# A 16-unit transformer kernel: when v and decayed k are split and spilled, and when the second down tile is scaled

## The edit

- In SyncE's program the decayed k of unit k is spilled at the end of its own stage `ahead(k)`, and no longer behind the spill of v in the next one.
- In the mixed slots ScalarE and GpSimd split decayed k and v of unit 14 + s at the end of slot s, and no longer in the slot behind it. VectorE masks the first scores of unit 1 already in slot 0, and the third pair of tiles before `out_sum(s, 0)`.
- In the full slots VectorE scales both down tiles at the end of the slot, and takes the statistics of the second one after `product(v, 0)` of the next slot. ScalarE normalises that tile after `silu(v, 1)`, and GpSimd takes its inverse deviation and its final sum one step later too.
- ScalarE runs one SiLU of one column before its first other activation.

```diff
--- before.py
+++ after.py
@@ -393,13 +393,13 @@
                     load_x(k + 3)
                 if k:
                     spill_v(k - 1)
-                    spill_kd(k - 1)
                     if 3 <= k + 2 < 12:
                         load_piece(k + 2)
                 spill_q(k)
                 spill_k(k)
                 if k + 2 < units:
                     turn_x(k + 2)
+                spill_kd(k)
                 if k == 0:
                     sp.dma_start(bo[:, :], b_out).then_inc(wout_in, 16)
                     for dst, src in ((mask[:, :, :], mask_c), (decay_q[:, :], decay_q_c), (lam[:, :], lam_c)):
@@ -427,7 +427,8 @@
                 attends = s < units
                 if n <= units:
                     spill_v(n - 1)
-                    spill_kd(n - 1)
+                    if s:
+                        spill_kd(n - 1)
                 if v >= 1:
                     store(v - 1, 0)
                 if 2 <= s + 1 < units:
@@ -572,6 +573,8 @@
             act.dma_start(gs_t[:, :], gate_s).then_inc(scl_in, 16)
             act.dma_start(us_t[:, :], up_s).then_inc(scl_in, 16)
             act.dma_start(ds_t[:, :], down_s).then_inc(scl_in, 16)
+            act.wait_ge(eps_d, 3)
+            nc.scalar.activation(small[:, 63:64], eps_t[:, 0, 0:1], ACT.Silu)
             x_normalise(0)
             x_hi(0)
             act.wait_ge(w_scale_d, 1)
@@ -603,10 +606,9 @@
 
             def early(s):
                 n, u = s + LEAD, s - 1
-                v_hi(n - 1)
+                if s == 0:
+                    v_hi(n - 1)
                 probs_hi(s, 0, 0)
-                if s:
-                    kd_hi(n - 1)
                 state_hi(s, 0)
                 q_hi(n, 0)
                 probs_hi(s, 0, 1)
@@ -623,25 +625,24 @@
                     x1_hi(u, 1)
                 probs_hi(s, 1, 1)
                 state_hi(s, 1)
+                kd_hi(n)
+                v_hi(n)
                 o_hi(s)
 
             def slot(s):
                 n, u, v = s + LEAD, s - 1, s - 2
                 attends, projects = s < units, u < units
-                if n == units:
-                    v_hi(n - 1)
-                    kd_hi(n - 1)
                 if attends:
                     probs_hi(s, 0, 0)
                 silu(v, 0)
                 if attends:
                     state_hi(s, 0)
+                h_hi(v, 0)
+                if attends:
+                    probs_hi(s, 0, 1)
+                silu(v, 1)
                 if v >= 1:
                     y2_normalise(v - 1, 1)
-                h_hi(v, 0)
-                if attends:
-                    probs_hi(s, 0, 1)
-                silu(v, 1)
                 h_hi(v, 1)
                 if projects:
                     y_normalise(u, 0)
@@ -1041,10 +1042,9 @@
             def early(s):
                 n, u = s + LEAD, s - 1
                 state_decay(s, 0)
-                v_lo(n - 1)
+                if s == 0:
+                    v_lo(n - 1)
                 probs_lo(s, 0, 0)
-                if s:
-                    kd_lo(n - 1)
                 q_lo(n, 0)
                 probs_lo(s, 0, 1)
                 q_lo(n, 1)
@@ -1062,24 +1062,23 @@
                     for t in range(T):
                         x1_lo(u, t)
                 probs_lo(s, 1, 1)
+                kd_lo(n)
+                v_lo(n)
 
             def slot(s):
                 n, u, v = s + LEAD, s - 1, s - 2
                 attends, projects = s < units, u < units
                 if attends:
                     state_decay(s, 0)
-                if n == units:
-                    v_lo(n - 1)
-                    kd_lo(n - 1)
                 if attends:
                     probs_lo(s, 0, 0)
+                h_lo(v, 0)
                 if v >= 1:
                     inverse_std_of(LN_Y2, v - 1, 1)
-                h_lo(v, 0)
+                if attends:
+                    probs_lo(s, 0, 1)
                 if v >= 1:
                     final(v - 1, 1)
-                if attends:
-                    probs_lo(s, 0, 1)
                 h_lo(v, 1)
                 if projects:
                     inverse_std_of(LN_Y, u, 0)
@@ -1424,7 +1423,8 @@
 
             def early(s):
                 n, u = s + LEAD, s - 1
-                masked(s, 0, 0)
+                if s == 0:
+                    masked(s, 0, 0)
                 carry_and_state(s, 0)
                 masked(s, 0, 1)
                 state_lo(s, 0)
@@ -1432,8 +1432,8 @@
                     for t in range(T):
                         y_moments(u, t)
                 k_lo(n, 2)
+                masked(s, 1, 0)
                 out_sum(s, 0)
-                masked(s, 1, 0)
                 if u >= 0:
                     x1_moments(u, 0)
                     x1_moments(u, 1)
@@ -1443,6 +1443,8 @@
                 carry_and_state(s, 1)
                 v_sum(n, 1)
                 state_lo(s, 1)
+                if s == 0:
+                    masked(s + 1, 0, 0)
                 o_max(s, 0)
                 out_sum(s, 1)
                 o_max(s, 1)
@@ -1452,14 +1454,12 @@
             def slot(s):
                 u, v = s - 1, s - 2
                 attends, projects = s < units, u < units
-                if v >= 1:
-                    y2_scale(v - 1, 1)
                 if attends:
                     masked(s, 0, 0)
                     carry_and_state(s, 0)
+                product(v, 0)
                 if v >= 1:
                     y2_moments(v - 1, 1)
-                product(v, 0)
                 if attends:
                     state_lo(s, 0)
                     masked(s, 0, 1)
@@ -1490,6 +1490,8 @@
                     state_lo(s, 1)
                     o_lo(s)
                 y2_scale(v, 0)
+                if v < units - 1:
+                    y2_scale(v, 1)
                 y2_moments(v, 0)
 
             for s in range(units + 2):
```

More of the change, by code:

```diff
@@ L638, in slot @@
                     state_hi(s, 0)
-                if v >= 1:
-                    y2_normalise(v - 1, 1)
                 h_hi(v, 0)
@@ L644, in slot @@
                 silu(v, 1)
+                if v >= 1:
+                    y2_normalise(v - 1, 1)
                 h_hi(v, 1)
```

## The program it belongs to

```python
def attn(x):                                  # x: 4 x 1024 x 512
    q, k, v = split(x @ w_qkv.T + b_qkv)      # 16 heads of 32
    # for every chunk of 128 tokens, S carried on:
    inter = (q * decay_q) @ S
    intra = ((q @ k.T) * dmask) @ v
    S = lam_c * S + (k * decay_k).T @ v
    return (inter + intra) @ w_out.T + b_out

def ffn(x):                                   # weights rounded to float8_e4m3fn
    h = silu((x @ gate_w) * gate_scale) * ((x @ up_w) * up_scale)
    return (h @ down_w) * down_scale

x = x + layernorm(attn(layernorm(x)))
x = x + layernorm(ffn(layernorm(x)))
```

## The kernel as it stood

| what | value |
|---|---|
| time, median of 3 runs | 999.03 us (996.81 to 999.39) |
| the profiled execution's own time | 997.04 us |
| its span | 995.2 us |
| TensorE, matmuls busy | 942.1 us (95%) |
| VectorE busy | 690.7 us (69%) |
| ScalarE busy | 506.0 us (51%) |
| GpSimd busy | 686.8 us (69%) |
| low half of decayed k (L964, GpSimd), mean of one | 1,276 ns, 32 of them |
| low half of scores (L989, GpSimd), mean of one | 1,162 ns, 128 of them |

### Profiler output for the unedited kernel

How to read it: one execution, slowest core, us unless ns; L and a number is a source line. 1 busy time by engine, 2 the same in 40 slices (tenths; PEclk the granted TensorE clock), 3 DMA queues, 4 the chain that set the end, 5 groups by cost and what they waited for, 6 DMA issues and landing times.

```text
span 995.2 us, 21723 instructions
## 1 busy us (share of the span) xinstructions
PE 942.1 (95%) x8362; PEld 698.2 (70%) x8362; DVE 690.7 (69%) x1355; ACT 506.0 (51%) x985; POOL 686.8 (69%) x837
## 2 busy tenths in 40 slices
PE   1999999999786999999999999999999999999996
PEld 1777777786565867777776777767677776777764
DVE  7998999885588766667666666767667676766322
ACT  3656565554555645446463545645445464544522
POOL 2799898886666857658595675848568584765733
PEclk9999999999899999999999999999999999999998
DMA  9699899989759956838386582947748395522110
GB/s 345 192 276 257 234 276 301 267 229 274 209 126 217 200 113 137 171 80 191 86 167 125 134 179 56 198 97 153 152 103 191 64 181 113 133 64 44 34 32 22
DMA packets 297640, 159.86 MB, mean 161 GB/s; under 512 B 141632, under 2 KB 272832, under 8 KB 297408
## 3 DMA queue, kind: packets, MB, share of 16 engines
q1 hardware_dynamic: 296672, 157.86, 66.5%
q10 hardware_dynamic: 864, 0.61, 0.2%
HBM read 82.93 MB, written 41.94 MB: 125 GB/s over the span
## 4 chain that ended last, share of the span: by engine, by line
PE 62%; DVE 12%; POOL 9%; issue 5%; DMA 5%; SPq 5%; ACT 3%; POOLq 0%; DVEq 0%; ACTq 0%
PE bank L825 25%; PE bank L843 15%; PE att L802 8%; PE bank L718 3%; DMA dram_kd<-kd_hl 3%; PE att L718 2%; DVE stats L1244 2%; PE bank L733 2%; POOL rstd L930 2%; POOL vv L973 2%; PE att L788 2%; DVE state L1304 2%; POOL kd_hl L964 1%; POOL rstd L934 1%; PE bank L746 1%
## 5 line engine op out<-in xcount | busy, mean ns | idle before, releaser
L825 PE MATMUL bank<-f_pool,up_q 128*128 128x256 f16 x1536 | 183.5, 273 | 5.9 <-DVE w_pool L1375 5.9
L825 PE MATMUL bank<-f_pool,gate_q 128*128 128x256 f16 x1536 | 183.4, 273 | 3.2 <-ACT w_pool L560 3.0
L843 PE MATMUL bank<-down_q,w_pool 128*128 128x512 f16 x768 | 168.3, 379 | 0.0
L825 PEld LDWEIGHTS bank<-f_pool,up_q 128*128 128x128 f16 x1536 | 149.2, 98 | 26.6 <-DVE w_pool L1375 9.5
L1375 DVE SCALAR_TENSOR_TENSOR w_pool<-bank,us_t,w_pool 128x256 f32<-128x256 f32 x192 | 84.1, 479 | 116.3 <-PE bank L825 82.6
L825 PEld LDWEIGHTS bank<-f_pool,gate_q 128*128 128x128 f16 x1536 | 146.8, 98 | 24.3 <-ACT w_pool L560 4.5
L989 POOL TENSOR_TENSOR att_pool<-p,att_pool 128x512 f16<-128x512 f32 x128 | 145.9, 1162 | 11.8 <-ACT att_pool L514 11.8
L927 POOL TENSOR_TENSOR rstd<-mv,eps_t 128x1 f32<-128x1 f32 (+1 forms) x112 | 30.7, 274 | 170.2 <-DVE mv L1247 169.2
L1003 POOL TENSOR_TENSOR w_pool<-w_pool 128x512 f16<-128x512 f32 x96 | 111.4, 1163 | 38.7 <-ACT w_pool L566 38.7
L843 PEld LDWEIGHTS bank<-down_q,w_pool 128*128 128x128 f16 x768 | 74.1, 98 | 86.9
L458 ACT ACTIVATE w_pool<-w_pool,rstd 128x512 f32<-128x512 f32 x32 | 26.0, 813 | 149.5 <-POOL rstd L934 149.5
(11 more groups left out here) (139 smaller groups left out, 1776.6 us busy)
## 6 DMA issues: line engine op xcount, KB each, us to landing
xr<-in_x SPq DMA_DIRECT2D x32, 512.0 KB, 4.5
dram_qk<-qk_hl SPq DMA_DIRECT2D x64, 256.0 KB, 5.0
att_pool<-dram_qk SPq DMA_DIRECT2D x64, 256.0 KB, 5.3
f_pool<-dram_qk SPq DMA_DIRECT2D x64, 256.0 KB, 5.3
dram_v<-vv SPq DMA_DIRECT2D x32, 256.0 KB, 3.0
dram_kd<-kd_hl SPq DMA_DIRECT2D x32, 256.0 KB, 3.7
qn_pool<-dram_qk SPq DMA_DIRECT2D x32, 256.0 KB, 6.4
out_x<-w_pool SPq DMA_DIRECT2D x32, 256.0 KB, 2.2
```

What stands on the lines that cost most here:

```text
L825: ins = nc.tensor.matmul(b[:, j * TOK:(j + 1) * TOK], w[:, k, o * P:(o + 1) * P], x1_hl[:, v % 2, part, k], start=(k == 0 and part == 0), ...
L843: ins = nc.tensor.matmul((b_gate, b_up)[t][:, :], h_hl[:, part, k, t * P:(t + 1) * P], down_q[:, k], start=(k == 0 and part == 0), stop=(k ...
```

## Measured

The edit hardly moved the run time (-0.27%).

| what | before | after |
|---|---|---|
| median of 19 runs each | 996.96 us (994.99 to 1001.0) | 995.01 us (994.01 to 995.88) |
| ratio, 95% interval | | 0.9973 (0.9965 to 0.9982) |
| the profiled execution's own time, its span | 997.04 us, 995.2 us | 995.7 us, 993.9 us |
| TensorE busy | 942.1 us | 946.5 us |

The account below looks back on a forecast made before the run. The prediction took TensorE to set the end almost everywhere (busy 942.1 of 995.2 us). Its terms, 5.2 + 1.5 + 3.2 + 2.5 + 5 = 17.4 us, less 4, left 13.4 below 999.0: 985.5 us, range 980 to 992.

Parts of the forecast that it names:

- four gaps of TensorE: Waits before the q copies, the attention product, the first SiLU and the full slots' product: 5.2, 3.2, 2.5 and 5 us.
- the clock: Around the q-copy gap and in the second mixed slot, granted clock 0.76 and 0.94; fewer gaps may return 1.5 us.
- the largest but one: Full slots: second down tile's statistics precede the product TensorE awaits, 5.9 us in 13 waits; product first wins about 5.
- The spill of decayed k: Last stage ahead of the mixed slots: spilled in its own stage, it lands early and closes TensorE's gap of 5.2 us.
- The late x: Risk in the 14 first stages: waiting for decayed k delays the x load, 1.3 us each, 18 us, ending at 1,003.
- The splits at the end of the mixed slots: Second mixed slot: four GpSimd splits of v and k moved into idle time release TensorE's 3.2 us before the attention product.
- took 4 us off its sum: Deduction of 4 us: masking the next unit's scores first delays the output projection, and other TensorE waits sit close behind.
- The first SiLU: It comes behind ScalarE's copies of v and k and its table load; TensorE waits 2.8 us, about 2.5 go.

## Review

### Why the prediction was wrong

The prediction added up five terms: four gaps of TensorE and the clock. One gap's term held, two gave nothing that can be told, the largest but one had the wrong sign, and the clock's is not settled.

**The main cause of the small gain: in the full slots the scaling of the second down tile was put ahead of the first tile's statistics.** The step of the prediction that failed is this: in the full slots TensorE waits for a product of VectorE (5.9 us in 13 waits), the statistics of the second down tile stand ahead of that product, and "with the product first, about 5 us go". It priced the order at one place on VectorE, and didn't follow what the other end of the same edit pushes back. The full slots' part alone made the kernel slower, from 996.7 to 1002.3 us, and taking it back out of the changed kernel gave 990.3 instead of 995.0 us. So this term cost 4.7 to 5.6 us where it was to win 5, which is about 10 of the 11 us that are missing. VectorE at the start of a full slot, before (start, length in us, engine, line, operation, output and inputs, how many; in brackets the idle time before it and what ended it):

```profile
616.50 0.69 DVE L1384 TENSOR_TENSOR w_pool<-bank,ds_t 128x512 f32<-128x512 f32 x1 [4.12 <-PE bank L843]
617.22 0.69 DVE L1244 BATCH_NORM_STATS2 stats<-w_pool 128x6 f32<-128x512 f32 x1
...
622.05 1.19 DVE L1304 TENSOR_TENSOR state<-bank,state_d 32x128 f32<-32x128 f32 x4 [1.54 <-issue]
623.27 0.69 DVE L1244 BATCH_NORM_STATS2 stats<-w_pool 128x6 f32<-128x512 f32 x1
624.00 0.18 DVE L1247 BATCH_NORM_AGGREGATE mv<-stats 128x2 f32<-128x6 f32 x1
624.21 0.88 DVE L1375 SCALAR_TENSOR_TENSOR w_pool<-bank,us_t,w_pool 128x256 f32<-128x256 f32 x2
```

And the same stretch after:

```profile
612.15 0.69 DVE L1383 TENSOR_TENSOR w_pool<-bank,ds_t 128x512 f32<-128x512 f32 x1 [4.12 <-PE bank L844]
613.01 0.69 DVE L1383 TENSOR_TENSOR w_pool<-bank,ds_t 128x512 f32<-128x512 f32 x1 [0.17 <-PE bank L844]
613.62 0.68 DVE L1243 BATCH_NORM_STATS2 stats<-w_pool 128x6 f32<-128x512 f32 x1
...
618.44 1.19 DVE L1303 TENSOR_TENSOR state<-bank,state_d 32x128 f32<-32x128 f32 x4 [2.13 <-issue]
619.66 0.88 DVE L1374 SCALAR_TENSOR_TENSOR w_pool<-bank,us_t,w_pool 128x256 f32<-128x256 f32 x2
620.45 0.68 DVE L1243 BATCH_NORM_STATS2 stats<-w_pool 128x6 f32<-128x512 f32 x1
```

From the first scaling to the first statistics it is 0.72 us before and 1.47 after. From the same point to the state update it is 5.55 and 6.29 us, and VectorE stands 2.13 instead of 1.54 us ahead of that update. To the product it is 7.71 and 7.51: of the 0.9 us of statistics that went out of the product's way, 0.2 arrive. The link between the statistics and the state update is GpSimd, here after:

```profile
614.60 0.19 POOL L928 TENSOR_TENSOR rstd<-mv,eps_t 128x1 f32<-128x1 f32 x1 [10.05 <-DVE mv L1246]
...
616.72 1.28 POOL L1010 TENSOR_TENSOR w_pool<-xr,w_pool 128x512 f32<-128x512 f32 x1 [0.93 <-ACT w_pool L459]
617.94 0.41 POOL L982 TENSOR_TENSOR state_d<-state,lam 128x128 f32<-128x128 f32 x1
```

GpSimd idled 10.05 us for those statistics, and only behind the inverse deviation and the final sum of that tile does it decay the state (L982), which ends at 618.35; VectorE's state update starts at 618.44. The product comes a little sooner, but the masks and the state's low half behind it run 0.7 us late through the slot, until TensorE stands before the second half of a score product and the next gate product starts late. The scores and the gate product before:

```profile
640.39 0.61 PE L746 MATMUL bank<-f_pool 128*128 128x128 f16 x8
640.84 1.04 PE L825 MATMUL bank<-f_pool,gate_q 128*128 128x256 f16 x8
```

And after:

```profile
635.83 0.39 PE L747 MATMUL bank<-f_pool 128*128 128x128 f16 x4
636.40 0.40 PE L747 MATMUL bank<-f_pool 128*128 128x128 f16 x4 [0.19 <-DVE p L1284]
636.64 0.82 PE L826 MATMUL bank<-f_pool,gate_q 128*128 128x256 f16 x6
```

From those scores to that gate product it is 0.81 us, and 0.45 before: 0.36 us lost, while 0.21 us are won at the product, so three of every four full slots take 0.15 us more (the longest 43.38 instead of 43.23), every fourth one 0.4 (42.99 instead of 42.56), and the last two 0.7 and 0.4 (37.88 instead of 37.15, 32.44 instead of 32.07). Two runs show that this is the cause. With the first tile's statistics put ahead of the second scaling the changed kernel took 984.6 us; with the decay of the state put ahead of the inverse deviation and the final sum, and VectorE's order left alone, it took 984.5 us. In both the longest full slots take 42.71 us, 0.5 less than before, and in the two traces the whole 0.5 us stand at the product that the prediction named: once the late statistics no longer hold up the state update, the term comes out at its full size. So the wait was read rightly, and the order that the change gave VectorE undid it. The link through the decay explains the slots with attention; in the last two, which have no decay, moving the decay changes nothing and the swap wins the 0.7 us back, so the late statistics cost there by another way, which no run here follows.

**The spill of decayed k: right, and worth more.** The prediction gave 5.2 us to issuing the spill ahead of the unit loads on SyncE's queue. Alone it won 6.3 us (989.8 against 996.2), and TensorE's gap of 5.2 us is down to 0.2. The queue of SyncE before shows the spill of unit 12 behind the loads of unit 1 and the spill of v:

```profile
238.24 2.17 SPq L343 DMA_DIRECT2D f_pool<-dram_qk  x4
240.45 1.23 SPq L349 DMA_DIRECT2D qn_pool<-dram_qk  x2
241.79 0.82 SPq L355 DMA_DIRECT2D f_pool<-dram_v  x1
242.67 0.97 SPq L328 DMA_DIRECT2D dram_v<-vv  x2
243.68 1.52 SPq L322 DMA_DIRECT2D dram_kd<-kd_hl  x2
```

With the spill moved alone, it goes out some 12 us earlier, ahead of the loads:

```profile
231.25 1.13 SPq L322 DMA_DIRECT2D dram_kd<-kd_hl  x2
232.42 3.36 SPq L343 DMA_DIRECT2D f_pool<-dram_qk  x4
```

ScalarE split decayed k at 251.25 us before, after 8.33 us of waiting, and at 241.53 in the changed kernel. The late x that the prediction named as its risk did not come: from 30 to 240 us TensorE is busy without a gap in the kernels before and after. (The price put on that risk, 999.0 + 18 - 13.4, is 1,003.6 us and not 1,003.)

**The splits at the end of the mixed slots: 3.2 us forecast, nothing won that can be told.** The prediction held that four splits on GpSimd keep TensorE waiting 3.2 us before the attention product, and that GpSimd's idle time can take them. With the old full slots, and splits, masks and SiLU moved beside the spill, the kernel stands at 0.9934 of before; with the spill alone at 0.9938. That wait stayed: 3.2 us with the spill alone, 2.8 with the splits moved. It ends when GpSimd has the low half of the scores (at 311.32 us before, 304.66 after), and what stands right ahead of that on GpSimd is, in both traces, inverse deviations and low halves that follow four normalisations on ScalarE, and not a split. The other waits of TensorE changed sides: between the kernel with the spill alone and the one with the splits, masks and SiLU beside it, those for the masked scores (4.1 us) and most of the one for the first SiLU (1.5 of 1.9) went, and 4.0 us more for the state's low half and 1.8 for the turned output came. For the moved splits fall on the time in which VectorE makes the low half of the state, which TensorE needs next. That work of VectorE and GpSimd in the second mixed slot before:

```profile
310.03 2.15 DVE L1315 SCALAR_TENSOR_TENSOR state_hl<-state,state_hl 32x128 f16<-32x128 f32 x4 [1.09 <-ACT state_hl L526]
...
308.99 2.33 POOL L989 TENSOR_TENSOR att_pool<-p,att_pool 128x512 f16<-128x512 f32 x2
```

And after, with the splits behind the scores:

```profile
303.93 4.37 DVE L1314 SCALAR_TENSOR_TENSOR state_hl<-state,state_hl 32x128 f16<-32x128 f32 x4 [0.61 <-ACT state_hl L527]
...
304.62 2.37 POOL L965 TENSOR_TENSOR kd_hl<-kd,kd_hl 128x512 f16<-128x512 f32 x2
306.96 2.36 POOL L974 TENSOR_TENSOR vv<-v,vv 128x512 f16<-128x512 f32 x2
```

The four pieces take 4.37 us instead of 2.15, and in the first mixed slot 2.92 instead of 1.17. The median piece is 282 ns. Of these four the first lasts 0.87 us and the others 1.15 to 1.16, as long as a GpSimd operation, and each of the four ends some 0.15 us after one of GpSimd's. TensorE waits 3.8 us for the low half in the two mixed slots (L765), and half a slot after the first of these waits 1.8 us for the turned output. For the latter the two masks that now stand ahead of the last output sum count too (1.3 us on VectorE); that is what the prediction had expected when it took 4 us off its sum. The trace agrees with the Trainium skill, "SBUF — State Buffer", section "SBUF: two separate sides": a VectorE operation with two inputs in SBUF and a GpSimd operation that reads SBUF lock each other out for a whole instruction. No run here moves the splits alone; that the parts beside the spill won nothing that can be told is measured, and that this is why is read from the traces.

**The first SiLU: 2.5 us forecast for moving its table load and the copies of v and k ahead of it out of the way, no gain that can be told.** With the early SiLU alone, which moves only the load (1.28 us), the kernel took 996.0 against 996.2 us. In the changed kernel TensorE's wait of 2.8 us for it is gone from the list, but its lead at the output projection of slot 2, behind it, is 5.8 us, where it had been 6.7 us at the attention product of mixed slot 1.

**The clock: 1.5 us forecast to come back, 1.8 us lost in this pair of traces.** While it had work, TensorE ran at 1.2 instead of 2.4 GHz in two stretches in either kernel (the clock is the third number from the right), the windows before:

```profile
256.00:263.00 7.00, 5.13 (x25) 3.64 (x26) 4.73 (x6) 4.97 (x11) 7.00 (x7) 0.52 1.07 301
...
311.00:314.30 3.30, 2.88 (x48) 2.91 (x49) 3.20 (x6) 0.00 (x0) 0.73 (x2) 0.50 1.26 274
```

and after:

```profile
273.30:276.70 3.40, 3.40 (x23) 2.60 (x21) 3.23 (x9) 0.00 (x0) 1.31 (x2) 0.50 0.02 5
304.00:314.30 10.30, 8.14 (x80) 6.94 (x81) 9.27 (x15) 3.44 (x6) 5.68 (x6) 0.50 0.58 135
```

It was busy at half speed for 8.0 us before and 11.5 after; half of that is lost, 4.0 and 5.8 us. The second stretch after begins at 304.0 us, within the 2.8 us for which TensorE stands ahead of the attention product at 304.76, and covers the first gate product of slot 2 (310.96). But these stretches are not a fixed trait of a kernel's order: in the traces of three other kernels with the mixed slots of the changed one, TensorE was busy at half speed for 8.8 to 8.9 us; with only the early SiLU added to the kernel before it was 4.0 us, and with only the full slots changed 11.7. So two traces can't settle this term, and no run here isolates it.

Together: 6.3 us from the spill, nothing that can be told from the splits, the masks and the SiLU, 4.7 to 5.6 us back in the full slots. That leaves 0.7 to 1.6 us; 2 to 3 were measured, and each of the parts is uncertain by 1 to 2 us.

### What to carry to other kernels

When an operation moves earlier on an engine, follow what it passes to every engine that waits for it, one full turn round: here 0.7 us on VectorE came back through ScalarE's normalisation, GpSimd's final sum and the state's decay. On an engine with a fixed order, work that nobody is waiting for (a final sum) should not stand ahead of a short operation that the next stage needs; moving one operation of 0.4 us won 10.5 us here (995.0 to 984.5). Before filling idle time of GpSimd, look at what VectorE does in it: here four VectorE operations with two SBUF inputs took 4.37 us beside the moved work, and 2.15 before. And check a wait's last releaser before pricing it: the 3.2 us before the attention product did not hang on the splits, and 2.8 of them are left with the splits moved.

### What was not expected of the hardware

- Four VectorE operations of 0.28 us each took 4.37 us beside a row of GpSimd operations of 1.2 us. They last 0.87, 1.16, 1.15 and 1.15 us, and each ends some 0.15 us after another GpSimd operation: by this each short one waited for another long one, and not all of them for one.
- A spill of unit 12 issued behind seven loads on the one queue of SyncE took 7.06 us to land by the chain of waits, where 3.7 us is the median of the same spill; issued ahead of those loads, some 12 us earlier, it took 4.56 us, and that was worth 6.3 us at the end.
